# Four graph layers on one core: PSUM operands and a ScalarE one-hot in the attention layer, row-wise attributes and a filter in PSUM in the convolutions

### What is the reference?

```python
# layer 2: attention over the edges (4 heads x 32)
h = (x @ W).reshape(N, H, C)
a_src = jnp.einsum('nhc,hc->nh', h, att_src)
a_dst = jnp.einsum('nhc,hc->nh', h, att_dst)
e = leaky_relu(a_src[src] + a_dst[dst], 0.2)
m = segment_max(e, dst)
ex = jnp.exp(e - m[dst])
s = segment_sum(ex, dst)
out = segment_sum(h[src] * (ex / (s[dst] + EPS))[:, :, None], dst).reshape(N, H * C) + bias
# layer 3: two convolutions; edge_attr is [212500, 50]
for l in range(2):
    h = concatenate([sa[batch], h], axis=1) @ lin1_w[l] + lin1_b[l]
    W = ssp(edge_attr @ mlp1_w[l] + mlp1_b[l]) @ mlp2_w[l] + mlp2_b[l]   # ssp(x) = softplus(x) - log 2
    W = W * C[:, None]
    msg = (h @ conv1_w[l])[src] * W
    agg = segment_sum(msg, dst)
    h = h + ssp(agg @ conv2_w[l] + conv2_b[l]) @ blin_w[l] + blin_b[l]
    sa = broadcast(sum(mean of h over all nodes))
x = layernorm(x + relu(h @ out_w + out_b))
```

### What does the change do?

In the attention layer the lane numbers used to build the one-hot `hot` are copied once to a PSUM bank. ScalarE writes the probabilities twice, to `msg` in SBUF as before and to PSUM, and the multiplication of the gathered rows reads them from PSUM. `hot_t` moves from one VectorE comparison to two ScalarE activations, relu(1 - |x - lane|). The bank of `ps_w` is now shared with `ps_a`.

In the convolutions the host hands the attributes over transposed and padded, and each group loads [50, 1024] straight into the layout that the first product reads; the turning and its copies are gone. The first product has two pairs of PSUM banks instead of one; its Relu is written back to PSUM and read there by VectorE. The filter's bias is added in place in PSUM, and the message is the product of that PSUM tile and the gathered rows. The row buffers become a ring of 4, and the indices are staged 4 groups ahead. In the second convolution a row is still added to the gathered rows, both in SBUF. The four pipelines unroll by four groups instead of two (`pipeline4`).

```diff
-        bk_a, bk_r, bk_q, bk_w, bk_m, bk_t, bk_s, bk_x = (bank(n) for n in ("ps_a", "ps_r", "ps_q", "ps_w", "ps_m", "ps_terms", "ps_slot", "ps_turn"))
+        bk_a, bk_r, bk_q, bk_l, bk_m, bk_t, bk_s, bk_x = (bank(n) for n in ("ps_a", "ps_r", "ps_q", "ps_lane", "ps_m", "ps_terms", "ps_slot", "ps_turn"))
+        bk_w = bk_a
+        ps_lane, ps_p = bk_l[:, 0:SLOTS], bk_l[:, SLOTS:SLOTS + GH].rearrange("p (k h) -> p k h", h=HEADS)
+        back = sb("back", [SLOTS, 1])
...
+                        pe.wait_ge(one["hot_t_ready"], u.no + 1)
...
+                        act.wait_ge(pair["near_in"][u.par], u.rnd * 48 + 48)
+                        if at is None or u.no >= 1:
+                            act.wait_ge(one["terms_done"], u.no)
+                        nc.scalar.activation(hot_t[:, :], loc_t[:, u.par, :], ACT.Abs, bias=back[:, 0:1]).then_inc(one["sized"], 1)
+                        act.wait_ge(one["sized"], u.no + 1)
+                        nc.scalar.activation(hot_t[:, :], hot_t[:, :], ACT.Relu, bias=1.0, scale=-1.0).then_inc(one["hot_t_ready"], 1)
...
+                        if at is None or u.no >= 1:
+                            act.wait_ge(one["msg_ready"], u.no)
+                        nc.scalar.activation(ps_p, e[:, u.par, :, :], ACT.Exp)
                         nc.scalar.activation(msg[:, u.par, :, D:ROW2], e[:, u.par, :, :], ACT.Exp).then_inc(one["prob_ready"], 1)
...
+                nc.vector.tensor_copy(ps_lane, m.lane[:, 0:SLOTS])
+                nc.vector.tensor_scalar(back[:, :], m.row[0:SLOTS, 0:1], -1.0, None, ALU.mult).then_inc(one["cleared"], 1)
...
-                        if at is None or u.no >= 1:
-                            v.wait_ge(one["terms_done"], u.no)
-                        nc.vector.tensor_scalar(hot_t[:, :], loc_t[:, u.par, :], m.row[0:SLOTS, 0:1], None, ALU.is_equal)
...
                         nc.vector.tensor_tensor(msg[:, c.par, :, 0:D].rearrange("p k (h c) -> p k h c", h=HEADS), rows_[:, c.slot, :, 0:D].rearrange("p k (h c) -> p k h c", h=HEADS),
-                                                msg[:, c.par, :, D:ROW2].unsqueeze(3).to_broadcast([P, G, HEADS, HD]), ALU.mult).then_inc(one["msg_ready"], 1)
+                                                ps_p.unsqueeze(3).to_broadcast([P, G, HEADS, HD]), ALU.mult).then_inc(one["msg_ready"], 1)
...
-                        nc.vector.tensor_tensor(hot[:, a.slot, :, :], m.lane[:, 0:SLOTS].unsqueeze(1).to_broadcast([P, G, SLOTS]),
+                        nc.vector.tensor_tensor(hot[:, a.slot, :, :], ps_lane.unsqueeze(1).to_broadcast([P, G, SLOTS]),
                                                 bc(cols(m.loc, a.no * G, G), SLOTS), ALU.is_equal)
...
-class Ssp:
-    def __init__(self, nc, ph):
-        self.nc = nc
-        self.pos, self.neg, self.log = ph.sb("ssp_pos", [P, 2, CH]), ph.sb("ssp_neg", [P, 2, CH]), ph.sb("ssp_log", [P, 2, CH])
-    def vector(self, out, par):
-        return self.nc.vector.scalar_tensor_tensor(out, self.pos[:, par, :], -LN2, self.log[:, par, :], ALU.add, ALU.add)
...
-        rows_, hot, idx = ph.sb("rows", [P, 2, G, D]), ph.sb("hot", [P, 2, G, P]), ph.sb("idx", [P, 2, G], I32)
-        attr, attr_t = ph.sb("attr", [P, 2, G, K]), ph.sb("attr_t", [K, GE])
-        act_t, filt, msg = ph.sb("act_t", [D, 2, GE]), ph.sb("filt", [P, 2, CT, D]), ph.sb("msg", [P, 2, G, D])
-        ssp = Ssp(nc, ph)
-        ps_t = [ph.ps(f"ps_t{i}", [K, CH]) for i in range(2)]
-        ps_1 = [ph.ps(f"ps_1{i}", [D, CH]) for i in range(2)]
+        R = 4
+        rows_, hot, idx = ph.sb("rows", [P, R, G, D]), ph.sb("hot", [P, 2, G, P]), ph.sb("idx", [P, R, G], I32)
+        attr_t, act_t, msg = ph.sb("attr_t", [K, 2, GE]), ph.sb("act_t", [D, 2, GE]), ph.sb("msg", [P, 2, G, D])
+        size, log = ph.sb("size", [D, 2, CH]), ph.sb("log", [D, 2, CH])
+        ps_1 = [[ph.ps(f"ps_1{i}{h}", [D, CH]) for h in range(2)] for i in range(2)]
         ps_2 = [ph.ps(f"ps_2{i}", [P, CT, D]) for i in range(2)]
         ps = ph.ps("ps", [P, GE])
...
             def load(f):
                 g = f(0)
-                sp.wait_ge(pair["attr_read"][g.par], g.rnd + 1)
-                sp.dma_start(flat(attr[:, g.par, :, :]),
-                             ins["edge_attr_50"][bass.ds(g.no * GE, GE), :].rearrange("(p j) f -> p (j f)", j=G)).then_inc(pair["attr_in"][g.par], 16)
-            whole = (NG - 2) // 2 * 2
-            pipeline(sp, whole, 0, load)
-            attr_parts = 0
-            for g in range(whole, NG):
-                par = g % 2
-                sp.wait_ge(pair["attr_read"][par], g // 2 + 1)
-                parts = last_attr_dmas(g)
-                for i, (p0, n, j) in enumerate(parts):
-                    at = g * GE + p0 * G
-                    load_part = sp.dma_start(flat(attr[p0:p0 + n, par, 0:j, :]),
-                                             ins["edge_attr_50"][at:at + n * j, :].rearrange("(p j) f -> p (j f)", j=j))
-                    if i < len(parts) - 1:
-                        load_part.then_inc(one["attr_part"], 16)
-                        attr_parts += 1
-                        sp.wait_ge(one["attr_part"], 16 * attr_parts)
-                    else:
-                        load_part.then_inc(pair["attr_in"][par], 16)
-                if not parts:
-                    sp.sem_inc(pair["attr_in"][par], 16)
+                sp.wait_ge(half["first_done"][1], g.no + 1)
+                sp.dma_start(attr_t[:, g.par, :], ins["edge_attr_50"][:, bass.ds(g.no * GE, GE)]).then_inc(pair["attr_in"][g.par], 16)
+            pipeline(sp, NG, 0, load)
...
-                pool.wait_ge(pair["idx_staged"][g.par], g.rnd + 1)
-                pool.wait_ge(pair["msg_ready"][g.par], g.rnd + 1)
+                pool.wait_ge(one["idx_staged"], g.no + 1)
+                pool.wait_ge(one["msg_all"], g.no + 1)
                 pool.sem_inc(one["gather_begun"], 1)
-                gather(nc, pool, m.table3, idx, rows_, g, pair["rows_in"])
-            pipeline(pool, NG, 0, run)
+                for k in range(G):
+                    pool.indirect_dma_start(out=rows_[:, g.slot, k, :], out_offset=None, in_=m.table3[:, :],
+                                            in_offset=bass.IndirectOffsetOnAxis(ap=idx[:, g.slot, k:k + 1], axis=0)).then_inc(rows_in[g.slot], 16)
+            pipeline4(pool, NG, 0, run)
...
                 if u := f(2):
+                    pe.wait_ge(pair["attr_in"][u.par], u.rnd * 16 + 16)
                     for h in range(2):
-                        pe.wait_ge(half["turned_copied"][0], u.no + 2)
-                        pe.wait_ge(half["turned_copied"][1], u.no + 2)
-                        pe.wait_ge(half["first_read"][h], u.no + 1)
-                        nc.tensor.matmul(ps_1[h][:, :], w1[:, :], attr_t[:, h * CH:(h + 1) * CH], start=True, stop=True).then_inc(half["first_done"][h], 1)
+                        pe.wait_ge(half["ssp_used"][h], u.no + 1)
+                        nc.tensor.matmul(ps_1[u.par][h][:, :], w1[:, :], attr_t[:, u.par, h * CH:(h + 1) * CH], start=True, stop=True).then_inc(half["first_done"][h], 1)
                 if a := f(1):
                     for h in range(2):
-                        pe.wait_ge(half["ssp_used"][h], a.no + 2)
-                        pe.wait_ge(half["filter_read"][h], a.no + 1)
+                        pe.wait_ge(half["ssp_used"][h], a.no + 3)
+                        pe.wait_ge(half["msg_half"][h], a.no + 1)
                         for k in range(CT):
                             at = h * CH + k * P
                             last = nc.tensor.matmul(ps_2[h][:, k, :], act_t[:, a.par, at:at + P], w2[:, :], start=True, stop=True)
                         last.then_inc(half["filter_done"][h], 1)
-                if t := f(3):
-                    pe.wait_ge(pair["attr_in"][t.par], t.rnd * 16 + 16)
-                    for h in range(2):
-                        pe.wait_ge(half["turned_copied"][h], t.no + 1)
-                        pe.sem_inc(one["turning"], 1)
-                        for j in range(CT):
-                            last = nc.tensor.transpose(ps_t[h][:, j * P:(j + 1) * P], attr[:, t.par, h * CT + j, :], m.ident[:, :])
-                        last.then_inc(half["turned"][h], 1)
                 if g := f(0):
                     windows.column(pe, g, reg)
-                    pe.wait_ge(pair["msg_ready"][g.par], g.rnd + 2)
+                    pe.wait_ge(pair["msg_ready"][g.par], g.rnd + 1)
                     windows.free(pe, g)
                     windows.product(pe, g, reg, [(ps, lambda k: msg[:, g.par, k, :])], hot)
                     pe.drain().then_inc(pair["summed"][g.par], 1)
-                if t:
-                    pe.wait_ge(half["turned"][1], t.no + 1)
-                    pe.sem_inc(pair["attr_read"][t.par], 1)
-            pipeline(pe, NG, 3, run)
+            pipeline4(pe, NG, 2, run)
...
+                if i := f(4):
+                    act.wait_ge(one["msg_all"], i.no + 1)
```

(76 more changed lines are left out.)

1 line of the change is left out of this document (removed).

### What did one profiled run look like?

How to read it: one execution, slowest core, us unless ns; L and a number is a source line. 1 busy time by engine, 2 the same in 40 slices (tenths; PEclk the granted TensorE clock), 3 DMA queues, 4 the chain that set the end, 5 groups by cost and what they waited for, 6 DMA issues and landing times. The chain is left out here.

```text
span 12363.8 us, 179127 instructions
## 1 busy us (share of the span) xinstructions
PE 7540.5 (61%) x45014; PEld 6074.1 (49%) x45015; DVE 6557.2 (53%) x20011; ACT 3615.5 (29%) x7724; POOL 8388.5 (68%) x8580
## 2 busy tenths in 40 slices
PE   2345555554222222477777776888888778888886
PEld 1244444443111111466666664666666546666664
DVE  7954454444222222544444446555555557777776
ACT  0000000003000000311111115666666556666665
POOL 0067777765777777677777765777777547777773
PEclk6566666666555555655555557777778778777777
DMA  1021112113212122422222223222222222222222
GB/s 45 10 76 52 52 52 52 52 49 97 53 52 53 52 53 52 117 65 65 65 65 65 65 59 108 70 70 69 70 70 70 57 60 71 70 70 71 70 70 70
DMA packets 546053, 789.11 MB, mean 64 GB/s; under 512 B 202335, under 2 KB 387167, under 8 KB 545805
## 3 DMA queue, kind: packets, MB, share of 16 engines
q0 software_dynamic: 280224, 595.14, 18.8%
q1 hardware_dynamic: 252510, 186.06, 5.4%
q10 hardware_dynamic: 13200, 6.56, 0.2%
HBM read 722.36 MB, written 71.15 MB: 64 GB/s over the span
## 5 line engine op out<-in xcount | busy, mean ns | idle before, releaser
L682 POOL DMA_INDIRECT s_rows<-table,s_idx x3328 | 3150.6, 947 | 1688.6 <-issue 1013.5
L626 POOL DMA_INDIRECT c_rows<-table,c_idx x3328 | 3272.3, 983 | 1291.2 <-issue 1047.4
L707 PE MATMUL s_ps_slot<-s_rows,s_hot 128*64 128x129 f32 (+1 forms) x6656 | 823.2, 427 | 2556.1 <-DMA s_rows<-table,s_idx 2556.1
L1429 POOL DMA_INDIRECT so_rows<-table,so_idx x1664 | 1736.4, 1044 | 520.2 <-issue 506.8
L707 PEld LDWEIGHTS s_ps_slot<-s_rows,s_hot 128*64 128x64 f32 x6656 | 659.2, 223 | 2652.5 <-DMA s_rows<-table,s_idx 1787.7
L2417 PEld LDWEIGHTS c_ps<-c_w,c_act_t 128*128 128x128 f32 x6656 | 1268.0, 293 | 851.3 <-issue 467.6
L2417 PE MATMUL c_ps<-c_w,c_act_t 128*128 128x128 f32 x6656 | 1373.4, 390 | 428.5 <-DVE c_act_t L2312 428.2
L762 DVE TENSOR_TENSOR acc<-acc,s_ps_turn 128x64 f32 x832 | 184.7, 222 | 2567.8 <-PE s_ps_turn L718 1528.9
L665 ACT COPY s_by_slot<-s_ps_slot 128x129 f32<-128x129 f32 (+1 forms) x416 | 111.1, 267 | 4031.5 <-PE s_ps_slot L707 4031.5
L2410 PE MATMUL c_ps<-c_attr_t,c_w 50*128 50x512 f32 x1664 | 950.0, 697 | 388.4 <-ACT c_attr_t L2468 289.7
L2491 DVE TENSOR_TENSOR c_filt<-c_ps,c_b 128x512 f32<-128x512 f32 x832 | 536.5, 686 | 1001.1 <-DMA c_rows<-table,c_idx 982.6
(11 more groups left out here) (353 smaller groups left out, 12604.9 us busy)
## 6 DMA issues: line engine op xcount, KB each, us to landing
c_attr<-in_edge_attr SPq DMA_DIRECT2D x414, 200.0 KB
s_rows<-table,s_idx POOLq DMA_INDIRECT x3328
c_rows<-table,c_idx POOLq DMA_INDIRECT x3328
so_rows<-table,so_idx POOLq DMA_INDIRECT x1664
so_loc_t<-loc_rows SPq DMA_DIRECT2D x208, 128.0 KB
n_x<-x SPq DMA_DIRECT2D x75, 256.0 KB, 3.7
x<-n_out POOLq DMA_DIRECT2D x75, 256.0 KB, 3.1
table<-n_tab POOLq DMA_DIRECT2D x50, 256.0 KB, 3.1
```

Of the source, the lines that this page charges most:

```text
L626: pool.indirect_dma_start(out=out[:, g.par, k, :], out_offset=None, in_=table[:, :], in_offset=bass.IndirectOffsetOnAxis(ap=idx[:, g.par, ...
L682: pool.indirect_dma_start(out=rows_[:, g.slot, k, 0:D], out_offset=None, in_=table[:, :], in_offset=bass.IndirectOffsetOnAxis(ap=idx[:, g. ...
L707: ins_ = nc.tensor.matmul(ps_slot[s.par][q * SLOTS:(q + 1) * SLOTS, 0:W], hot[:, s.slot, t, :], rows_[:, s.slot, t, :], start=k == 0, stop ...
L1429: pool.indirect_dma_start(out=rows_[:, g.slot, k, :], out_offset=None, in_=m.table2[:, :], in_offset=bass.IndirectOffsetOnAxis(ap=idx[:, g ...
```

### How long did it take before?

| | us |
|---|---|
| median of three executions | 12360.9 (12351.03 to 12380.38) |
| the profiled execution: time, span | 12365.59, 12363.8 |

### What did the forecast say?

GpSimd's gathers were taken to bound the three changed stages; about 145 us from the attention layer, 65 and 35 from the convolutions and 15 from index waits and loop overhead made 260 us, so 12,100 us, range 12,040 to 12,220.

### What happened to the run time?

New time over old: 0.9757, so faster.

The changed kernel takes 12063.95 us (median of 12062.2 to 12066.01), against 12360.9 before: a ratio of 0.9757 with a 95% interval of 0.9735 to 0.9779.

A forecast was written before the change was run, and what follows sets the result against it.

The forecast's parts named there:

- the three stages: Attention layer and two convolutions, 2242, 2174 and 2162 us before, claimed to run at the pace of GpSimd's gathers.
- The forecast's floor: Least time of each gather stage: 0.944 us a gather plus about 0.30 us issue, at least 2073 us for 1664.
- on SBUF operands alone: Claim that a gather starting while VectorE works only on SBUF operands is held until that ends, 1.30 us under `hot_t`.
- The forecast's comparison with the filter addition: Convolutions: a gather takes 1.13 us under the softplus addition, 0.95 under the filter addition, which reads PSUM.
- the three operations of the attention layer: VectorE's row multiplication, `hot` and `hot_t`, moved to PSUM operands or ScalarE; about 145 of 152 us expected back.
- the forecast's 2 us a group: Attention layer: estimated time of ScalarE's two new activations, said to fit before TensorE needs them.
- The estimate of 145 us for the attention layer, 65 and 35 for the convolutions' held gathers: Time expected back from held gathers in the attention layer, first and second convolution; the second keeps its SBUF row addition.
- The one 14.5 us gather: Attention layer: a single long gather, set aside before counting 152 us of excess above the floor.
- index waits and loop overhead: On GpSimd: a further gain that might come back, 15 us.
- Turning and attribute copies give nothing themselves: Convolutions: the removed turning and attribute copies lie off the path, so no gain of their own.
- The way to a slower kernel: Convolutions: TensorE loses transposes, clock falls to 1.2 GHz, 11.4 us a group against 10.4, total 12,610 us; slower given 0.04.

### Why was the prediction right, and where its terms were off?

- The forecast was that the three stages run at the pace of GpSimd's gathers. That was right. A gather of 0.944 us with 0.305 us of issue ahead of it makes 1.249 us, and from the first to the last of 1664 that is 2077 us. The first convolution went from 2173.6 to 2076.9 us, the attention layer from 2242.3 to 2089.4 us. The forecast's floor, 1.245 us a gather and 2073 us, was 4 us low, as it took the issue time rounded down.
- The main cause of the 297 us: gathers are no longer held by VectorE instructions that read two tensors from SBUF, nor by the building of `hot_t`, which left VectorE. The two profiled executions are 303.4 us apart, and the gathers' busy time fell by 166.0 us in the attention layer (1736.4 to 1570.4), by 70.9 in the first convolution and by 38.2 in the second, 275.1 in all. With nothing but the operands of the convolutions put back in SBUF the changed kernel took 12247.8 us instead of 12064; with nothing but the attention layer's probabilities and lanes put back it took 12270.1 us. In both the VectorE instructions kept their length and gathers that started inside them went from 0.94 to 1.44 us in the first and 1.75 us in the second, to name one of each.
- The Trainium skill, in the page "SBUF — State Buffer", section "SBUF: two separate sides", says that VectorE and GpSimd share one pair of SBUF ports as an exclusive lock, taken by a VectorE instruction with two SBUF inputs or in a two-port mode, and that the other blocks until the end. The trace agrees on the side of the gathers: one that started with 0.91 us of the multiplication left was 0.81 us late, and none was with the same multiplication reading PSUM. It doesn't show the other side: the row addition stayed 1.28 us long with a gather started 0.05 us ahead of it.
- The forecast named the held gathers' cause too widely, as VectorE working "on SBUF operands alone". The accumulator's clearing writes SBUF for 10.83 us and lets gathers through at 0.94 us. The one-hots of the convolutions, with one tensor and per-partition numbers from SBUF, do nearly so: 232 gathers started during one in the first convolution before, together 4.2 us longer, and only one took over 1 us. The forecast's comparison with the filter addition, which reads PSUM, rested on a gather that started with only 0.25 us of the addition left. Over that convolution 199 gathers started during a filter addition. The 14 that took over 1 us started at its very end, ahead of the message product, and the other 185 weren't held, so the reading holds.
- The forecast took `hot_t` as its example and expected the three operations of the attention layer to share the gain. With `hot_t` alone back on VectorE the layer is 15.3 us longer, and with the other two alone back in SBUF 187.3 us. The two don't add up to the 152.9 us of the layer, because each shifts where in a group the gathers start: with the operands back in SBUF 171 gathers were held under the one-hot, for 75.2 us, and in the kernel before two. In the kernel before, the multiplication held 204 gathers for 111.8 us and `hot_t` 146 for 36.1 us, so there `hot_t` was about a third of the multiplication. The two ScalarE activations that replace it take 1.15 and 1.06 us, close to the forecast's 2 us a group, and TensorE waited for them only 0.8 us in all, so they fit in as forecast.
- The estimate of 145 us for the attention layer, 65 and 35 for the convolutions' held gathers: measured 152.9 (length), 70.9 and 38.2 (busy). Good sizes, since they were read as the excess of busy time over 0.944 us a gather. But the attention layer's came about otherwise than forecast. The one 14.5 us gather was set aside as no part of it; it was a hold too, and went. So the busy time fell by 166.0 us, and 13.1 us came back as idle time, 11.1 us of it in ten pauses of about 1.4 us, one every 80 gathers late in the layer. That the 152.9 us lie so near the forecast's 145 is in part luck.
- The term for "index waits and loop overhead", 15 us, was the mis-sized one: it measured 25.7 + 25.8 = 51.5 us of idle time. It wasn't loop overhead. Before, GpSimd stood still for about 2.1 us instead of 0.3 after every 112 gathers, 14 times in each convolution, and in the changed kernel's convolutions it never did. I had seen only the sum of the idle time ("issue", 526 us in 1642 gaps, a mean of 0.320) and not that 14 gaps made up the excess. The kernel before with GpSimd's loop unrolled by four, and with the attributes as rows, kept the pauses; the changed kernel held to two groups ahead stayed without them. Two differences were not tested apart: the four row buffers with a landing semaphore each, and the indices, ready about 26 us before a group's first gather instead of about 6. What makes the pauses is open.
- Something more came back that the forecast left out: 13.7 us after the attention layer's last gather. In the attention layer the other engines now set nearly the same pace as GpSimd: a group's gathers may start once the message of six groups before is done, and at 6281.90 us that one had ended 0.95 us earlier, where before, at the same group, it was 16.0 us. ScalarE waited 395.9 us for gathered rows before and 34.1 after, and TensorE starts the next stage 48.8 us after the last gather instead of 38.1. Of the 13.7 us that is 10.7. That gap differs between kernels with the same code, too: 266.2 and 270.8 us in two variants of the changed kernel whose attention layer was left as it is.
- "Turning and attribute copies give nothing themselves" was right: with these alone taken out of the kernel before the time was 12357.2 us against 12366.4, ratio 0.9996 (0.9987 to 1.0006).
- The way to a slower kernel, that TensorE's clock falls without the transposes, was half right. The granted clock fell from 0.79 to 0.69 in equal stretches, that is, more of the time was spent at 1.2 GHz of its two levels. A second product took 422 ns instead of 389. With only the transposes and their copies taken out of the kernel before, the clock was 0.68, so it goes with them. But it stayed above the 1.2 GHz (0.50) that the forecast feared for the whole stage, and VectorE still waited 557 us for gathered rows in the first convolution: TensorE was not the limit.

### What carries over to other kernels?

Where GpSimd's gathers set the pace, compare their mean with their median: the difference times the count is what something holds them for, and the timeline names the instruction in which the long ones start. One operand of that VectorE instruction in PSUM freed them here at no cost in the instruction's length (1.21 us for the multiplication either way). Taking an instruction off VectorE helps only as far as gathers were held under it. Read the result by stage: the row addition, left with both tensors in SBUF, made its stage vary by 67 us with the phase, from changes made elsewhere.

### What did the runs show of the hardware?

- A held gather ends 0.81 to 0.84 us after the VectorE instruction: 6004.08 after 6003.24 (multiplication in SBUF), 5167.04 after 5166.23 (one-hot). Over all the runs, gathers that started within the multiplication, the message product, the softplus or the row addition and were held mostly ended in that range. A small shift decides: the row addition held a gather that began 0.04 us after it by 0.52 us, and one that began 0.05 us before it not at all.
- `hot_t` on VectorE, a comparison of one tensor in bf16, held gathers that had already begun as well: with it alone back there, 58 gathers that began 0.14 to 0.45 us ahead of it ended 0.12 us after its end. The clearing of 10.83 us let gathers through at 0.94 us, and of 232 gathers that started during a one-hot in the first convolution before, one took over 1 us.
- Yet an instruction can hold a gather before its own start: the one-hot that stood behind a 10.83 us clearing held one for 12.8 us, from 1.56 us ahead of the clearing on. With the lanes in PSUM that hold was gone, and gathers started during the same clearing took 0.94 us.
- The second convolution was 2097.9 us long in the changed kernel, 2128.5 with the gathers held to two groups ahead, and, with its own code untouched, 2132.3 with the attention layer's operands back in SBUF and 2165.2 with `hot_t` back on VectorE. The gathers over 1 us were 49, 108, 116 and 170, and those that started under the row addition were together 20.4, 52.3, 56.0 and 87.4 us longer than 0.944 us each, which is nearly all that the gathers' busy time differs by.
- GpSimd paused for about 2.1 us every 112 gathers in the convolutions with two row buffers, and never there with four. In the attention layer, with six, it didn't pause before and paused ten times for about 1.4 us, every 80 gathers, in the changed kernel. All these pauses stand between the first and the second gather of a group, where the code has no wait. No run tells what makes them.
